# A decoder layer in one software pipeline: other places for two issues on SyncE and one step on TensorE

## The chip, the cores and the metric

One Trainium2 chip; the kernel runs on one of its cores. The core has TensorE (PE, matrix products and transposes), VectorE (DVE), ScalarE (ACT), GpSimd (POOL) and SyncE (SP), which here issues every transfer of the loop. The metric is the time of one execution on the device, in microseconds (us).

## The reference

A decoder layer in float32 over a batch of 16, with 256 tokens of 256 features, and a context of 256 tokens of 128 features for each. Three parts follow each other, each on a layer norm of the running sum:

```python
x = x + attn(layernorm(x))                 # one head; softmax over axis 1, the queries
x = x + xattn(layernorm(x), ctx, ctx)      # 16 heads of 16, softmax over keys, then @ Wo + bo
x = x + ffn(layernorm(x))                  # token-shift mix; sigmoid(xr Wr) * (relu(xk Wk)^2 Wv)
```

## The kernel before

Each of the 16 batch entries is one piece of work, called a batch here; tokens lie in two tiles of 128. A batch goes through a long row of steps on five engines. Matrix products are made from two parts of each operand, a rounded one and its remainder, three products each (`mm3`, L890), so a product of 256 x 256 is 12 matmuls.

The steps of the second part matter here. For a batch, PE makes the query and key products, then 16 products per batch for maxima (`max0` to `max15`, L995), which DVE reduces (L1174). PE turns the maxima into rows (`turn`, L980), DVE writes them to the tile mxT (L1171), and SP moves these as two rows into the query stack QX (`rows`, L516). With them the scores come out with their maxima subtracted, so `head0` of a batch (L1007) waits for that transfer. ScalarE takes the exponential of each head (L789; there are two score banks, so head h waits for exponential h-2), and PE weighs the values in four groups of four heads (`weigh0` to `weigh3`, L1022). ScalarE takes the sums out of the bank in two halves (L796), and SP sends each half through memory: it writes the output (`o_write0` and `o_write1`, L525), reads the denominators (`den_read`, L533) and the values (`val_read`, L544). DVE takes reciprocals (L1182), SP writes them (`rec_write`, L551) and reads them back spread over the features (`rec_read`, L558). POOL multiplies values and reciprocals (`divide`, L664), ScalarE copies the product to catT (`cat_hi`, L803), POOL makes the remainder (`cat_lo`, L668), and PE has the projection by Wo (`proj`, a product into the bank tailb, L890). DVE adds the residual (`projected`, L1189), takes the statistics of the third layer norm, applies it (`apply3`, L1122), and PE transposes the result (`h3T`, L898) for the feed-forward part.

All steps run as a software pipeline. For each engine there is a list that is worked off strictly in order: `FILL` for the beginning, `ORDER` for the loop, `DRAIN` for the end. `name@2` in ORDER is the step of the batch two before the newest one in that engine's pass. The loop runs over batches 8 to 15, two to a pass, four passes; the lists of FILL and DRAIN are written out. In a pass of PE, heads of one batch stand beside the projection of the batch before it, the maxima of the next one, and the first attention of the one after. In DVE's list the part around the projection reads:

```python
stats1@0 gT_lo@1 moments1@0 self_max@1 projected@4 stats3@4 moments3@4 k_lo@1 apply3@4 max_take0@2
max_take1@2 self_rec@1 pT_lo@1 max_take2@2 max_take3@2 mix0@4 max_take4@2 mix1@4 attended@1 max_take5@2
```

and in ScalarE's list

```python
exp0@2 exp1@2 cat_hi0@3 exp2@2 cat_hi1@3 exp3@2 v_take@0 exp4@2 exp5@2 self_exp@0 exp6@2 k_hi@0 exp7@2
```

SP clears the last row of the other query stack (`q_zero`, L494), which waits for the last score of the batch before (`score_filled`), and then goes on through its list.

Of the kernel before, what the change touches and what calls it, by code (L numbers as in the profile page):

```python
# [149 lines left out]

ORDER = {
    "sync": """
        load_c@1 o_write0@4 res_late@3 q_zero@2 load_x@0 den_read0@4 val_read0@4 o_write1@4 k_stack1@2
        rec_write0@4 den_read1@4 k_stack0@2 rec_write1@4 rec_read0@4 val_read1@4 rows@3 rec_read1@4 q_stack0@2
        q_stack1@2 store@5""",
    "gpsimd": """
        step@5 mix_lo0@5 mix_lo1@5 rstd2@2 act_sq@5 act_lo@5 divide0@4 last_sum@5 divide1@4 cat_lo0@4 cat_lo1@4
# [6 lines left out]
    "tensor": """  # L164
        head13@3 max5@2 out@1 head14@3 head15@3 max6@2 weigh2@3 weigh3@3 max7@2 max8@2 gate@4 max9@2 max10@2
        h2T@1 max11@2 key@4 max12@2 max13@2 qT@1 max14@2 max15@2 turn@2 hT@0 value@4 ctxT@0 gT@0 head0@2 head1@2
        v@0 head2@2 head3@2 t@0 head4@2 head5@2 proj@3 head6@2 kT@0 head7@2 weigh0@2 max0@1 head8@2 pT@0 max1@1
        head9@2 weigh1@2 h3T@3 head10@2 max2@1 max3@1 head11@2 vx@0 max4@1 head12@2""",
    "vector": """
        max_take7@3 max_take8@3 apply2@2 max_take9@3 rec0@4 max_take10@3 max_take11@3 h2T_lo@2 apply1@1  # L170
# [1114 lines left out]
```

## Time and profile before

| | |
|---|---|
| median of 3 runs | 616.21 us (612.34 to 617.45) |
| profiled execution: time | 617.66 us |
| profiled execution: span from the first to the last instruction | 615.9 us |
| PE busy | 541.4 us, 88% |
| DVE busy | 420.7 us, 68% |
| ACT busy | 337.4 us, 55% |
| POOL busy | 275.6 us, 45% |
| mean granted clock of PE | 0.975 |

Busy time leaves out register, branch, semaphore and issuing instructions. A row of the timeline gives start, busy time, engine, line, operation, the tile written and the tiles read, the count of merged instructions and, in brackets, the idle time of the engine before it and what released it. In the chain of waits each row is what released the next one, with the start and its time on the chain. Lines are those of the kernel; L890 and L898 are those of helpers, so the tiles tell the step.

### The profile page before, as it was taken

How to read it: one execution, taken by the hardware profiler on the slowest of the kernel's cores; microseconds unless marked ns; L12 is line 12 of the kernel's file. 1: busy time of each engine (PE TensorE's matmuls, PEld its weight loads, DVE VectorE, ACT ScalarE, POOL GpSimd, SP SyncE). 2: the span in 40 equal slices, each digit the busy share in tenths (PEclk: the TensorE clock that was granted, in tenths of full speed). 3: DMA queues.
4: the chain of work that ended last, by engine and by line, in shares of the span. 5: the costliest groups of instructions: out<-in, count | busy, mean ns of one | idle time of the engine just before them, and what ended most of it. 6: DMA issues, size and time to landing. Idle time of an engine off the chain costs nothing.

```text
span 615.9 us, 13557 instructions
## 1 busy us (share of the span) xinstructions
PE 541.4 (88%) x4327; PEld 447.0 (73%) x4327; DVE 420.7 (68%) x923; ACT 337.4 (55%) x684; POOL 275.6 (45%) x320
## 2 busy tenths in 40 slices
PE   6398997989998897989899999999898999798996
PEld 6385766777776777777687878787777686666785
DVE  4178594876968496867869696969695969563220
ACT  3251555638474564748384757566665657454511
POOL 5036113344553444526353636454545553525353
PEclk9699999998999899999999999999999999989999
DMA  4546536263546637273655555564737463711200
GB/s 122 103 92 110 77 87 115 70 129 83 115 78 132 122 99 121 70 133 87 121 116 98 112 121 104 126 108 113 121 103 119 109 95 89 115 42 55 97 26 18
DMA packets 74474, 60.88 MB, mean 99 GB/s; under 512 B 16033, under 2 KB 72385, under 8 KB 74433
## 3 DMA queue, kind: packets, MB, share of 16 engines
q1 hardware_dynamic: 74432, 60.36, 48.9%
q8 instruction: 23, 0.38, 0.3%
q14 instruction: 19, 0.15, 0.1%
HBM read 17.57 MB, written 12.85 MB: 49 GB/s over the span
## 4 chain that ended last, share of the span: by engine, by line
PE 43%; DMA 18%; SPq 14%; DVE 10%; issue 8%; POOL 3%; ACT 3%; POOLq 0%; DVEq 0%; ACTq 0%
PE work L890 11%; PE score L1007 9%; DMA hden<-o_dram 8%; PE tailb L890 7%; PE outb L1022 6%; PE max L995 4%; DVE mx L1174 4%; SPq L485 4%; DMA OR<-r_dram 3%; DMA QX<-mxT 3%; DMA cin<-in_ctx 2%; SPq L544 2%; PE work L898 2%; PE tailb L898 1%; SPq L551 1%
## 5 line engine op out<-in xcount | busy, mean ns | idle before, releaser
L1174 DVE TENSOR_REDUCE mx<-max 128x2 f32<-128x512 f32 x256 | 166.9, 681 | 15.1 <-PE max L995 12.7
L789 ACT ACTIVATE E<-score 128x512 f32<-128x512 f32 x256 | 144.6, 597 | 41.7 <-PE score L1007 38.7
L1007 PE MATMUL score<-QX,KX 128*128 128x256 f32 x512 | 98.9, 297 | 20.2 <-DMA QX<-mxT 11.9
L995 PE MATMUL max<-KX,QX 128*128 128x512 f32 x256 | 103.7, 441 | 7.3 <-DVE mx L1174 4.3
L1007 PEld LDWEIGHTS score<-QX,KX 128*128 128x128 f32 x512 | 79.0, 193 | 35.4 <-ACT E L789 15.6
L995 PEld LDWEIGHTS max<-KX,QX 128*128 128x128 f32 x256 | 45.5, 189 | 35.4 <-DVE mx L1174 23.7
L1022 PE MATMUL outb<-E,VX 128*32 128x256 f32 x1024 | 67.9, 392 | 0.0
L664 POOL TENSOR_TENSOR OD<-OD,OR 128x256 f32<-128x256 f32 x32 | 23.4, 732 | 80.4 <-DMA OR<-r_dram 52.1
L1022 PEld LDWEIGHTS outb<-E,VX 128*32 128x32 f32 x1024 | 28.0, 111 | 23.7 <-issue 6.2
L688 POOL TENSOR_TENSOR step<-act 128x512 f32<-128x512 f32 x16 | 16.7, 1042 | 63.0 <-ACT act L821 63.0
L1144 DVE TENSOR_REDUCE nmax<-work 128x2 f32<-128x512 f32 x15 | 10.4, 692 | 43.2 <-PE work L890 43.2
L638 POOL TENSOR_TENSOR V<-v_full,V 128x512 fp32r<-128x512 f32 x16 | 20.5, 1284 | 43.1 <-ACT V L775 34.8
L681 POOL TENSOR_TENSOR XR<-mixr,XR 128x512 fp32r<-128x512 f32 x16 | 20.8, 1297 | 34.4 <-ACT XR L812 20.1
L1189 DVE TENSOR_TENSOR x<-tailb,x1b_late 128x512 f32<-128x512 f32 x16 | 11.1, 692 | 35.7 <-PE tailb L890 35.7
L633 POOL TENSOR_TENSOR rs<-ve,half 128x2 f32<-128x2 f32 x48 | 33.4, 696 | 3.8
L1122 DVE SCALAR_TENSOR_TENSOR h<-x,mv,rs 128x256 f32<-128x256 f32 x64 | 31.4, 531 | 5.0 <-POOL rs L633 4.8
L890 PE MATMUL tailb<-w_wo,catT 128*128 128x256 f32 x192 | 29.1, 306 | 2.2 <-POOL catT L668 2.1
L631 POOL TENSOR_TENSOR ve<-mv,eps 128x2 f32<-128x2 f32 x48 | 9.5, 197 | 47.9 <-DVE mv L1115 47.8
L673 POOL TENSOR_TENSOR step<-h3T 128x512 f32<-128x512 f32 x16 | 16.7, 1041 | 30.3 <-ACT h3T L807 30.3
L890 PEld LDWEIGHTS tailb<-w_wo,catT 128*128 128x128 f32 x192 | 26.8, 212 | 3.1 <-issue 2.9
L890 PE MATMUL tailb<-w_wvf,KA 128*128 128x256 f32 x192 | 26.6, 288 | 2.5 <-POOL KA L693 2.5
L890 PE MATMUL work<-HT,w_m 128*128 128x256 f32 x180 | 25.1, 288 | 3.7 <-DVE HT L1131 3.5
(159 smaller groups left out, 1167.3 us busy)
## 6 DMA issues: line engine op xcount, KB each, us to landing
KX<-KS SPq DMA_DIRECT2D x96, 128.0 KB, 4.2
QX<-QS SPq DMA_DIRECT2D x96, 128.0 KB, 4.8
o_dram<-OU SPq DMA_DIRECT2D x32, 256.0 KB, 2.2
xin<-in_x SPq DMA_DIRECT2D x16, 256.0 KB, 2.8
x1b_late<-x1b SPq DMA_DIRECT2D x16, 256.0 KB, 2.3
OD<-o_dram SPq DMA_DIRECT2D x32, 128.0 KB
OR<-r_dram SPq DMA_DIRECT2D x32, 128.0 KB
out<-ff SPq DMA_DIRECT2D x16, 256.0 KB, 4.1
```

Source lines behind the costliest of these rows:

```text
L485: sp.dma_start(dst[row:row + DK, heads, :].bitcast(F32), parts[:, par, part, :].bitcast(F32)).then_inc(done, 16)
L633: pool.tensor_tensor(ln["rs"][:, :], ln["ve"][:, :], half[:, :], ALU.pow).then_inc(ln["s_rs"], 1)
L638: pool.tensor_tensor(parts[:, 1, :, :], full[:, :, :], parts[:, 0, :, :].bitcast(F32), ALU.subtract).then_inc(done, 1)
L664: pool.tensor_tensor(OD[:, t, :], OD[:, t, :], OR[:, t, :], ALU.mult).then_inc(cat_ready[t], 1)
L681: pool.tensor_tensor(parts[:, 1, :, :], full[:, :, :], parts[:, 0, :, :].bitcast(F32), ALU.subtract).then_inc(mix_lo[n], 1)
L789: act_e.activation(E[:, h % PB, :], scoreb[h % 2][:, :], ACT.Exp, scale=HEAD_SCALE).then_inc(exp_done, 1)
L890: ins = pe.matmul(dst, lhs[:, a, k, cols_l], rhs[:, b, k, cols_r], start=(k == 0 and i == 0), stop=(k == tiles - 1 and i == 2))
L995: ins = pe.matmul(max_bank(name)[:, :], QX[n][:, i, tile(t)], KX[n][:, i:H:HB, :], start=True, stop=True)
L1007: ins = pe.matmul(scoreb[h % 2][:, T * t:T * (t + 1)], KX[n][:, h, tile(t)], QX[n][:, h % HB, :], start=True, stop=True)
L1022: ins = pe.matmul(outb[VW * j:VW * (j + 1), T * (g % 2):T * (g % 2 + 1)], VX[n][:, t, h, :], E[:, h % PB, T * t:T * (t + 1)], start=(t == ...
L1122: ins = dve.scalar_tensor_tensor(out=ln["h"][:, t, :], in0=src[:, t, :], scalar=ln["mv"][:, t, 0:1], in1=ln["rs"][:, t:t + 1].to_broadcast ...
L1174: dve.tensor_reduce(mx[:, t, i:H:HB], max_bank(name)[:, :].rearrange("p (h k) -> p h k", h=2), AX.X, ALU.max).then_inc(max_taken, 1)
```

## The change

Only two lists of ORDER change. SP: `o_write1` stands in front of `val_read0`, `den_read1` in front of `rec_write0`, and `rows` in front of `rec_read0` and `val_read1`. PE: `proj` stands behind `weigh0`, and `max0` behind `head8` and `pT`, beside `max1`. FILL, DRAIN and the lists of the other engines stay.

```diff
     "sync": """
-        load_c@1 o_write0@4 res_late@3 q_zero@2 load_x@0 den_read0@4 val_read0@4 o_write1@4 k_stack1@2
-        rec_write0@4 den_read1@4 k_stack0@2 rec_write1@4 rec_read0@4 val_read1@4 rows@3 rec_read1@4 q_stack0@2
+        load_c@1 o_write0@4 res_late@3 q_zero@2 load_x@0 den_read0@4 o_write1@4 val_read0@4 k_stack1@2
+        den_read1@4 rec_write0@4 k_stack0@2 rec_write1@4 rows@3 rec_read0@4 val_read1@4 rec_read1@4 q_stack0@2
         q_stack1@2 store@5""",
     "tensor": """
-        v@0 head2@2 head3@2 t@0 head4@2 head5@2 proj@3 head6@2 kT@0 head7@2 weigh0@2 max0@1 head8@2 pT@0 max1@1
+        v@0 head2@2 head3@2 t@0 head4@2 head5@2 kT@0 head6@2 head7@2 weigh0@2 proj@3 head8@2 pT@0 max0@1 max1@1
```

On PE, in the first half of a pass of the loop, behind the first self-attention scores: `score` is a head (two matmuls each), `tailb<-w_wo,catT` the projection, `work<-CT,w_k` kT, `outb` the first weighing. Before:

```order
L1005 REGISTER_ALU
L1007 MATMUL score<-QX,KX 128x256 x2
L1029 REGISTER_ALU
L890 MATMUL tailb<-w_wo,catT 128x256 x12
L1005 REGISTER_ALU
L1007 MATMUL score<-QX,KX 128x256 x2
L927 REGISTER_ALU
L890 MATMUL work<-CT,w_k 128x256 x6
L1005 REGISTER_ALU
L1007 MATMUL score<-QX,KX 128x256 x2
L1018 REGISTER_ALU
L1022 MATMUL outb<-E,VX 32x256 x8
```

The same place of the changed kernel, from the step behind head 5 on:

```order
L927 REGISTER_ALU
L890 MATMUL work<-CT,w_k 128x256 x6
L1005 REGISTER_ALU
L1007 MATMUL score<-QX,KX 128x256 x2
L1005 REGISTER_ALU
L1007 MATMUL score<-QX,KX 128x256 x2
L1018 REGISTER_ALU
L1022 MATMUL outb<-E,VX 32x256 x8
L1029 REGISTER_ALU
L890 MATMUL tailb<-w_wo,catT 128x256 x12
```

The projection has moved behind kT, two heads and the weighing.

On SP, between the write of the second reciprocals (`r_dram<-hrec`) and the query stacks, before; `OR<-r_dram` is a read of reciprocals, `OD<-o_dram` one of values, `QX<-mxT` the rows of maxima:

```order
L551 DMA r_dram<-hrec 128x16
L429 ISA
L558 DMA OR<-r_dram 128x1x256
L429 ISA
L544 DMA OD<-o_dram 128x1x256
L429 ISA
L516 DMA QX<-mxT 2x8x256
L429 ISA
L558 DMA OR<-r_dram 128x1x256
```

And of the changed kernel:

```order
L551 DMA r_dram<-hrec 128x16
L429 ISA
L516 DMA QX<-mxT 2x8x256
L429 ISA
L558 DMA OR<-r_dram 128x1x256
L429 ISA
L544 DMA OD<-o_dram 128x1x256
L429 ISA
L558 DMA OR<-r_dram 128x1x256
```

The rows are issued two transfers sooner, and these two behind them.

## Rows read from the trace of the kernel before

**Rows 1.** The page's busy shares: busy us, share of the span, instructions.
```profile
PE 541.4 (88%) x4327; PEld 447.0 (73%) x4327; DVE 420.7 (68%) x923; ACT 337.4 (55%) x684; POOL 275.6 (45%) x320
```

**Rows 2.** The chain of waits, 373 to 406: start us, us, what.
```profile
373.60 0.73 PE score L1007 x4
...
378.11 1.41 PE tailb L890 x12
379.52 0.23 PE score L1007 x2
379.75 0.70 PE work L890 x6
...
380.69 1.00 PE outb L1022 x16
...
389.55 0.61 SPq L494
...
401.67 0.64 SPq L558
...
402.50 0.62 SPq L544
...
403.31 2.35 DMA QX<-mxT
```

**Rows 3.** Timeline of PE, first scores of five batches, h3T and gT.
```profile
274.20 0.74 PE L1007 MATMUL score<-QX,KX 128*128 128x256 f32 x4 [1.21 <-DMA QX<-mxT]
...
308.40 0.74 PE L1007 MATMUL score<-QX,KX 128*128 128x256 f32 x4 [1.97 <-DMA QX<-mxT]
...
384.19 0.66 PE L898 MATMUL tailb<-ident,h 128*128 128x128 f32 x4
...
402.98 1.67 PE L890 MATMUL work<-HT,w_m 128*128 128x256 f32 x12
405.79 0.74 PE L1007 MATMUL score<-QX,KX 128*128 128x256 f32 x4 [1.14 <-DMA QX<-mxT]
...
470.54 0.74 PE L1007 MATMUL score<-QX,KX 128*128 128x256 f32 x4 [1.37 <-DMA QX<-mxT]
...
502.88 0.64 PE L1007 MATMUL score<-QX,KX 128*128 128x256 f32 x4
```

**Rows 4.** Timeline of DVE, from the projection's sum to the last maxima.
```profile
379.73 0.69 DVE L1189 TENSOR_TENSOR x<-tailb,x1b_late 128x512 f32<-128x512 f32 x1 [0.73 <-PE tailb L890]
...
382.67 0.88 DVE L1122 SCALAR_TENSOR_TENSOR h<-x,mv,rs 128x256 f32<-128x256 f32 x2 [0.32 <-POOL rs L633]
...
389.08 0.88 DVE L1160 SCALAR_TENSOR_TENSOR x<-work,rden,xin 128x256 f32<-128x256 f32 x2 [0.17 <-PE work L890]
...
399.11 1.29 DVE L1174 TENSOR_REDUCE mx<-max 128x2 f32<-128x512 f32 x2 [0.28 <-PE max L995]
400.87 0.25 DVE L1182 RECIPROCAL hrec<-hden 128x16 f32<-128x16 f32 x1 [0.47 <-DMA hden<-o_dram]
```

**Rows 5.** Table of windows, the same stretch: busy us of each engine, clock, DMA.
```profile
core 0: us, PE busy (x) PEld busy (x) DVE busy (x) ACT busy (x) POOL busy (x), PEclk, DMA share, GB/s
379.73:400.40 20.67, 19.55 (x171) 15.12 (x169) 19.51 (x43) 13.99 (x28) 10.31 (x13) 1.00 0.46 110
```

**Rows 6.** Timeline of ACT: the second copy to catT, exponentials 4 and 5.
```profile
408.71 0.41 ACT L803 ACTIVATE catT<-OD 128x256 fp32r<-128x256 f32 x1
...
410.12 1.09 ACT L789 ACTIVATE E<-score 128x512 f32<-128x512 f32 x2
```

**Rows 7.** Timeline of POOL: the second product of two periods.
```profile
311.05 0.74 POOL L664 TENSOR_TENSOR OD<-OD,OR 128x256 f32<-128x256 f32 x1 [2.74 <-issue]
...
407.77 0.74 POOL L664 TENSOR_TENSOR OD<-OD,OR 128x256 f32<-128x256 f32 x1 [1.30 <-issue]
```

**Rows 8.** Timeline of SP: the second read of reciprocals of the same two periods.
```profile
305.85 0.60 SPq L558 DMA_DIRECT2D OR<-r_dram  x1
...
404.06 0.60 SPq L558 DMA_DIRECT2D OR<-r_dram  x1
```

## The prediction

> **What bounds the kernel now.** I read the page first, for the busy shares: TensorE (PE) 88%, VectorE (DVE) 68% [rows 1]. Those are means over the span; what a change in the loop is worth has to come from one period of the loop. So I then read the chain of waits over one such period [rows 2]. The reader is to see a closed round: PE's scores of a batch start at 373.60, the last of them releases SP's clearing of the row (L494) at 389.55, SP works through its list, issues two reads (L558 at 401.67, L544 at 402.50) and then the rows of maxima (L516) at 403.31; these land 2.35 us later, and the next batch's scores start at 405.79. One round is 405.79 - 373.60 = 32.2 us. PE's own rows [rows 3] say how much of it is really a wait: 1.14 us in front of the score at 405.79, released by the row transfer. Such a wait, 1.1 to 2.0 us, stands in front of each batch's first score in the loop but the last; four of these scores stand in the rows.
>
> Then I asked what comes next if that wait goes. The rows of DVE [rows 4] start with x (L1189), the sum that takes the projection, at 379.73, and end with the last pair of maxima at 399.11 + 1.29 = 400.40. The table of windows for just this stretch [rows 5] has DVE busy 19.51 of 20.67 us, and PE 19.55. So behind the projection's sum DVE has no slack to speak of: whatever delays that sum by 1 us delays the last maximum by about 1 us, and from there on the transposes and PE's next scores.
>
> **The change part by part.** *Rows in front of two reads.* The two reads cost SP 402.50 - 401.67 = 0.83 and 403.31 - 402.50 = 0.81 us [rows 2], so the rows go out 1.6 us earlier. The reads' total is the same, so the second read of reciprocals (L558 at 404.06, 14.5 us after L494 [rows 2, 8]) stays where it is counted from L494. Worth: at most PE's wait of 1.14, since gT (L890, start 402.98 [rows 3]) is a group of 12 products, 1.41 us on the chain [rows 2], and ends at 404.39.
>
> *Output write 1 in front of value read 0, denominator read 1 in front of reciprocal write 0.* Both move an issue by under 1 us. DVE's reciprocal at 400.87 waited 0.47 us for the denominators [rows 4], so this gives between 0 and 0.47 us to the maxima's transposed rows and HT behind it; I take 0.2, as the transfer of the write must land first. The value read that slips back has its product on Pool waiting for the reciprocals, which SP issues many entries later anyway; that cover gone, it would cost its 0.8.
>
> *The projection behind the first weighing.* On PE two heads (0.23 each; one of the two stands in the rows), kT (0.70) and the first weighing (1.00) [rows 2] now come ahead of it: 2.16 us later after the first score. PE's work is the same in sum, and max0 behind the head and pT costs nothing, since DVE takes it only after apply3 (L1122), much later. But DVE's sum, and all that is queued behind it in order (the statistics, KS, apply3, every maximum), starts 2.16 later. Cover would be DVE idle time; [rows 5] leaves 20.67 - 19.51 = 1.16, of which the 0.17 before x (L1160) is a wait for PE that goes, and the 0.32 before h (L1122) is the latency of the chain itself [rows 4]. Bounds: 0 if all were hidden, 2.16 if none; I take 2.16 less 0.17.
>
> PE feels it at h3T (L898), which needs apply3's result: apply3 ends at 382.67 + 0.88 = 383.55, 5.4 after the projection's start at 378.11, and h3T ran 6.1 after it, at 384.19 [rows 2 to 4]. Now the 2.16 of moved work no longer lies between, PE gets there 3.9 after the projection and waits some 1.6 us for DVE. From h3T to L494 it was 389.55 - 384.19 = 5.4; so L494 comes 5.5 + 5.4 = 10.9 after the projection.
>
> *The round as a sum.* From the projection to the next possible score: 404.39 - 378.11 = 26.3, less 0.17 and 0.2, is 25.9. From the score to the projection it was 378.11 - 373.60 = 4.5; with the moved work 6.7. That would be 32.6, if nothing else held PE up.
>
> *What is late next.* Something does. Pool's second product (L664) starts at 407.77 and takes 0.74, so it ends 408.51 - 389.55 = 19.0 after L494 [rows 2, 7]. The next score now comes 25.9 - 10.9 = 15.0 after L494 instead of 16.2, so that product ends 3.9 us after the score (408.51 - 405.79 = 2.7 before). On ScalarE its copy (L803) stands in the queue ahead of exponentials 3, 4 and 5: from that copy at 408.71 to the end of exponential 5 at 410.12 + 1.09 it is 2.5 us without a gap [rows 6]. So exponential 5 ends 6.4 after the score, and only then can head 7 (0.23) and the weighing (1.00) run ahead of the projection: 7.6. The round becomes 7.6 + 25.9 = **33.5 us**, against 32.2.
>
> In the slow early periods the second read of reciprocals took 311.05 - 305.85 = 5.2 us to the product, against 407.77 - 404.06 = 3.7 later [rows 7, 8]; I see three such in the loop. Each puts 1.5 us on top.
>
> *Sum.* The scores of seven batches, from 274.20 to 470.54 [rows 3], span six periods, 196.3 us. Now 6 x 33.5 = 201.0 (+4.7), and 2 slow landings among them, +3.0. Ahead of them, PE's order is still the old one while SP's is new: the score at 274.20 gains between its wait, 1.21 [rows 3], and the 1.6 of SP; -1.4. The last period in the loop, 470.54 to 502.88 [rows 3], does not wait for the rows at all; there the late projection costs 7.6 - 4.5 less 0.4, +2.7. The projection behind the score at 502.88 is still in the changed order, +2.0, and the drain that follows starts from DVE's maxima. In all -1.4 + 4.7 + 3.0 + 2.7 + 2.0 = +11.0, on the profiled execution's 617.7: 628.7. That execution lies 1.45 above the median of the runs, 616.2, so about **627**.
>
> **A rule weighed.** DVE's 19.51 of 20.67 us [rows 5] stand against a share of 68% in the span [rows 1]. The Trainium skill (Perfetto Trace Analysis, section Identifying the Most-Contended Engine) says to judge Vector by occupancy and to optimize the engine with the highest one first. Taken over the span that points to PE, and a wait of PE taken away would be pure gain, as in the first rival; taken over this stretch, the trace does not agree.
>
> **The rivals.** (1) *Faster: DVE catches up.* If the late sum were hidden, the rows' wait goes and nothing replaces it. Six waits between 1.14 and 1.97 [rows 3], 1.3 each as an estimate, and the 1.4 in front: 617.7 - 9.2 = 608.5, 607 by the median. For it: PE is the busiest engine and does wait there. Against it: DVE's 1.16 us of idle time in that stretch. It decides if DVE can absorb more than 1.1 us of the 2.16.
> (2) *About the same: only DVE's chain grows.* If the reciprocals arrive early enough not to hold the exponentials, the round is 32.6: 6 x 32.6 = 195.6 (-0.7), -1.4, then 2.16 - 0.4 = +1.8 and +2.0: +1.7, so 619.4, or 618 by the median. For it: fewer transfers stand between the denominators and the rows. Against: the read is issued no earlier, counted from L494.
> (3) *Slower still: every landing is slow.* Five more at 1.5: +7.4, 634.6 by the median. For it: it happened in three periods of this trace; against: it stopped there by itself.
> That the change does nothing is no rival: the order of both engines' instructions differs in the loop.
>
> **How the numbers follow.** The forecast (the projection's delay runs through DVE, and the copy holds the exponentials) gets 0.55, with a range of its own from 622 to 633; (1) 0.11, (2) 0.22, (3) 0.12. The range 612 to 636 leaves out (1) and the upper part of (3). What a measurement can tell from no change is about 1%, 610.0 to 622.4: faster 0.10 is (1) nearly whole; within 1% is (2) and a little of the forecast, 0.25; slower 0.65 is the rest.
>
> **What would show it.** In the changed profile, in mid-loop: the projection starts 7 to 8 us after the first score instead of 4.5; PE's wait for the row transfer at the first score is under 0.3; PE waits 1 to 2 us before h3T, released by DVE's h (L1122); DVE's wait before x (L1189) grows from 0.73 to 2 or more [rows 4]; ScalarE's copy waits for Pool's product in most periods; first score to first score is 33 to 34 us. The clock should stay at 2.4 GHz: it is granted in full (1.00) in the window above, with PE waiting over 1 us in each round [rows 3, 5]. If the round is under 32 us, the claim that DVE has no slack is wrong; if it is 32.6, only the step through ScalarE is.

## The result, and the profile after

The changed kernel takes 657.1 us (median; 647.7 to 661.1) beside 614.3 before: a ratio of 1.0692 with an interval of 1.0599 to 1.0784, slower by some 42 us. The forecast of 627 had the direction and a quarter of the size. The profiled execution took 657.34 us, its span is 655.5 us, its mean granted clock 0.950, against 617.66, 615.9 and 0.975. Some executions run slower at a lower granted clock (here the one of 661.1 us, at 0.944); ratios and intervals leave them out, medians do not.

The busy shares of the changed kernel, from its page, and three of the waits that grew, from the table of waits (who waited for whom, us in total, times, longest):

```profile
PE 559.4 (85%) x4327; PEld 459.8 (70%) x4327; DVE 416.3 (64%) x923; ACT 337.9 (52%) x684; POOL 275.4 (42%) x320
```

```profile
DVE x L1189 <- PE tailb L890: 87.9, 16, 10.1
ACT catT L803 <- POOL OD L664: 39.8, 18, 4.2
PEld score L1007 <- ACT E L789: 36.0, 33, 4.1
```

DVE, ACT and POOL are busy as long as before, to about 1% [rows 1]. PE is busy 18 us longer with the same 4327 matmuls. DVE waits 87.9 us for the projection, 35.7 before.

One period on PE, and the first scores that bound the sum of the prediction (timeline, the counterpart of [rows 3]):

```profile
270.30 0.64 PE L1007 MATMUL score<-QX,KX 128*128 128x256 f32 x4
...
348.82 0.63 PE L1007 MATMUL score<-QX,KX 128*128 128x256 f32 x4
...
356.00 0.50 PE L1007 MATMUL score<-QX,KX 128*128 128x256 f32 x2 [2.99 <-ACT E L789]
...
358.14 1.94 PE L1022 MATMUL outb<-E,VX 128*32 128x256 f32 x16
360.00 2.10 PE L890 MATMUL tailb<-w_wo,catT 128*128 128x256 f32 x12
...
366.11 0.63 PE L898 MATMUL tailb<-ident,h 128*128 128x128 f32 x4 [1.62 <-DVE h L1122]
...
388.41 0.64 PE L1007 MATMUL score<-QX,KX 128*128 128x256 f32 x4
...
500.93 0.64 PE L1007 MATMUL score<-QX,KX 128*128 128x256 f32 x4
...
539.51 0.64 PE L1007 MATMUL score<-QX,KX 128*128 128x256 f32 x4
```

The wait for the rows is gone: no first score of the loop waits. In its place PE waits 2.99 us at head 5 for an exponential and 1.62 us at h3T for DVE. The period is 388.41 - 348.82 = 39.6 us: 11.2 to the projection, 28.4 from there.

What held the exponential, on SP, POOL and ACT (timelines, the counterpart of [rows 6 to 8]):

```profile
333.49 0.61 SPq L494 DMA_DIRECT2D QX<-KX  x1
...
346.01 0.59 SPq L516 DMA_DIRECT2D QX<-mxT  x1
346.78 0.67 SPq L558 DMA_DIRECT2D OR<-r_dram  x1
347.63 0.59 SPq L544 DMA_DIRECT2D OD<-o_dram  x1
348.39 0.57 SPq L558 DMA_DIRECT2D OR<-r_dram  x1
```

```profile
354.29 0.72 POOL L664 TENSOR_TENSOR OD<-OD,OR 128x256 f32<-128x256 f32 x1 [2.54 <-issue]
```

```profile
355.04 0.42 ACT L803 ACTIVATE catT<-OD 128x256 fp32r<-128x256 f32 x1 [3.30 <-POOL OD L664]
...
356.32 1.09 ACT L789 ACTIVATE E<-score 128x512 f32<-128x512 f32 x2
```

The second read of reciprocals is issued 14.9 us after L494, as the forecast had it (14.5), but the product starts 5.9 us later instead of 3.7. The copy waits 3.3 us for it, with exponentials 3 to 5 queued behind.

The product needs two reads, the values (L544, issued 347.63) and the reciprocals (L558, issued 348.39). The chain of waits shows when the values landed:

```profile
347.63 4.59 DMA OD<-o_dram
352.22 2.06 issue
354.29 0.73 POOL OD L664
```

The values are there at 352.22, and the product starts 2.06 us later (`issue` is time for which this view names no releaser). The trace's semaphore counts name the other read: the last part of the second reciprocals' read arrives at 354.16. So it is in the seven loop periods from 270 on, in every kernel of this document: the product starts 0.1 to 0.3 us behind that arrival, and the values are there 1.5 us or more before it. From the issue of this read to the product it is 4.5 to 6.8 us in the changed kernel, 5.6 on average; in the same periods of the kernel before 3.6 to 5.2, 4.1 on average.

DVE, and the granted clock in windows of 2 us (the counterpart of [rows 4, 5]; the column after POOL is the clock):

```profile
362.14 0.69 DVE L1189 TENSOR_TENSOR x<-tailb,x1b_late 128x512 f32<-128x512 f32 x1 [8.43 <-PE tailb L890]
...
372.60 0.88 DVE L1160 SCALAR_TENSOR_TENSOR x<-work,rden,xin 128x256 f32<-128x256 f32 x2 [1.38 <-PE work L890]
...
384.80 0.25 DVE L1182 RECIPROCAL hrec<-hden 128x16 f32<-128x16 f32 x1 [0.88 <-DMA hden<-o_dram]
```

```profile
core 0: us, PE busy (x) PEld busy (x) DVE busy (x) ACT busy (x) POOL busy (x), PEclk, DMA share, GB/s
...
354.00:356.00 2.00, 0.00 (x1) 0.00 (x1) 0.00 (x0) 0.96 (x3) 1.71 (x3) 1.00 1.19 137
356.00:358.00 2.00, 2.00 (x12) 1.72 (x12) 0.00 (x0) 2.00 (x6) 2.00 (x3) 0.89 0.91 190
358.00:360.00 2.00, 2.00 (x17) 0.60 (x16) 0.00 (x0) 2.00 (x7) 1.71 (x3) 0.50 0.09 27
...
368.00:370.00 2.00, 2.00 (x10) 1.90 (x10) 2.00 (x5) 1.19 (x2) 0.49 (x1) 0.50 0.00 0
```

PE idles through 354 to 356, and soon after it comes back the clock is at 0.50 (0.89 in the window from 356, 0.50 in the next), the level of 1.2 GHz: the weighing takes 1.94 us where it took 1.00 [rows 2], the projection 2.10. It idles again before 366.11, and 368 to 370 is at 0.50 too; DVE then waits 1.38 us for PE's products, where it waited 0.17 [rows 4]. The Trainium skill (TensorE: Matmul & The Clock Gate, Part 1: The HAM clock gate) says that the clock has only these two levels and follows how busy PE has been of late. The rows agree: both windows at 0.50 lie behind such an idle stretch.

### The profile page after: what moved, and what is told of

Its sections match the earlier page's. It is cut to its first block, busy times and chain, and to the rows that moved or that the text cites. A ratio compares the mean times of both kernels' runs of the same rounds, so it can differ in the third digit from the quotient of the medians.

```text
span 655.5 us, 13557 instructions
## 1 busy us (share of the span) xinstructions
PE 559.4 (85%) x4327; PEld 459.8 (70%) x4327; DVE 416.3 (64%) x923; ACT 337.9 (52%) x684; POOL 275.4 (42%) x320
## 4 chain that ended last, share of the span: by engine, by line
PE 41%; DMA 19%; DVE 12%; SPq 10%; issue 9%; POOL 5%; ACT 4%; POOLq 0%; DVEq 0%; ACTq 0%
PE work L890 10%; DMA hden<-o_dram 8%; PE score L1007 8%; PE outb L1022 8%; PE tailb L890 7%; DMA OR<-r_dram 5%; PE max L995 4%; DVE mx L1174 4%; SPq L485 4%; DMA OD<-o_dram 2%; DMA cin<-in_ctx 2%; DVE h L1122 2%; PE tailb L898 1%; DVE st L1106 1%; ACT E L789 1%
## 5 line engine op out<-in xcount | busy, mean ns | idle before, releaser
L1007 PE MATMUL score<-QX,KX 128*128 128x256 f32 x512 | 103.4, 309 | 29.7 <-ACT E L789 27.0
L1007 PEld LDWEIGHTS score<-QX,KX 128*128 128x128 f32 x512 | 83.0, 204 | 44.5 <-ACT E L789 36.0
L995 PE MATMUL max<-KX,QX 128*128 128x512 f32 x256 | 105.1, 448 | 8.1 <-DVE mx L1174 4.3
L1022 PE MATMUL outb<-E,VX 128*32 128x256 f32 x1024 | 70.9, 405 | 0.0
L1189 DVE TENSOR_TENSOR x<-tailb,x1b_late 128x512 f32<-128x512 f32 x16 | 11.1, 692 | 87.9 <-PE tailb L890 87.9
L803 ACT ACTIVATE catT<-OD 128x256 fp32r<-128x256 f32 x32 | 13.4, 417 | 39.9 <-POOL OD L664 39.8
```

What stands on the lines that cost most here:

```text
L995: ins = pe.matmul(max_bank(name)[:, :], QX[n][:, i, tile(t)], KX[n][:, i:H:HB, :], start=True, stop=True)
L1007: ins = pe.matmul(scoreb[h % 2][:, T * t:T * (t + 1)], KX[n][:, h, tile(t)], QX[n][:, h % HB, :], start=True, stop=True)
L1022: ins = pe.matmul(outb[VW * j:VW * (j + 1), T * (g % 2):T * (g % 2 + 1)], VX[n][:, t, h, :], E[:, h % PB, T * t:T * (t + 1)], start=(t == ...
```

## The experiments

The table has means over eight periods of each profiled execution: from the nine first scores and projections on PE's timeline (for the changed kernel 235.75 to 539.51, so 37.97 us a period; the first of the eight still has PE's old order), and the waits in the brackets of the first score and of the second copy. The ratio is to the kernel before on the same chip. The last four kernels below are told in the text alone.

| kernel | median us | ratio [interval] | score to projection | projection to score | wait for rows | copy waits |
|---|---|---|---|---|---|---|
| before | 612.7 to 617.7 | 1 | 4.6 | 28.2 | 1.4 | 0.4 |
| changed | 657.1 | 1.069 [1.060, 1.078] | 10.5 | 27.5 | 0 | 3.1 |
| SyncE's part alone | 633.5 | see text | 6.8 | 27.9 | 0 | 2.5 |
| rows alone | 631.0 | 1.028 [1.021, 1.036] | 7.1 | 28.1 | 0 | 2.8 |
| TensorE's part alone | 636.5 | 1.030 [1.018, 1.042] | 7.1 | 28.1 | 1.4 | 0.3 |
| half of that way | 627.7 | 1.017 [1.011, 1.023] | 6.3 | 28.3 | 1.9 | 0.2 |
| changed, copy later | 630.4 | 1.025 [1.017, 1.034] | 7.4 | 26.9 | 0 | 1.0 |
| changed, PE kept busy | 645.2 | 1.048 [1.040, 1.056] | 9.7 | 26.8 | 0 | 3.1 |
| changed, values read early | 632.9 | 1.033 [1.026, 1.040] | 7.5 | 27.5 | 0.5 | 1.0 |
| changed, both repairs | 634.5 | 1.026 [1.018, 1.034] | 6.9 | 28.1 | 0.8 | 0.4 |

**SyncE's part alone.** The lines of the change for `sync`, with PE's list as before.

> Only SP's part of the change; PE's order is that of before. Theory A (the second product of POOL comes late against the scores, its copy on ScalarE holds exponential 3 and so PE, whose clock then falls to 1.2 GHz): the scores start earlier against SP's list here too, so the copy should wait 2 to 4 us in most loop periods, the projection starts 7 to 8 us after the first score, a period is 35 to 37 us and the time 630 to 645 us. Theory B (the late place of the projection, through DVE, is what costs): SP's part only takes away PE's wait for the rows, a period is 31 us and the time 603 to 612 us.

The median is 633.5 us; its two quicker runs took 622.5 and 630.1 beside 615.7 before, too few for a ratio. Slower, as theory A said, though 7 to 14 us by these two and not 15 to 29; theory B, in which this part is a gain, falls. PE's timeline:

```profile
347.41 0.80 PE L1007 MATMUL score<-QX,KX 128*128 128x256 f32 x2 [3.07 <-ACT E L789]
348.00 2.83 PE L890 MATMUL tailb<-w_wo,catT 128*128 128x256 f32 x12
```

The wait for rows is gone here too, and a longer one at head 5 stands in its place; the projection behind it takes 2.83 us instead of 1.57, as the granted clock is 0.50 from 346.4 to 353.2.

**The rows alone.** The kernel before, with

```diff
-... rec_write1@4 rec_read0@4 val_read1@4 rows@3 rec_read1@4
+... rec_write1@4 rows@3 rec_read0@4 val_read1@4 rec_read1@4
```

> The kernel before, of which only the rows of maxima are moved: in front of the first reciprocals' read and the values' second read, as the change has them; output write 1, the second read of denominators and PE stay as before. Theory A: the rows carry the whole cost of SyncE's part, since they put both reads 0.8 us later and next to the query stack, so that ScalarE's copy waits 2 to 3.4 us for Pool's product in every period, as with SyncE's part alone: 628 to 640 us. Theory B: output write 1 ahead of the values' first read costs part of it, by putting divide 0 and Pool's whole queue later; then the rows alone give 612 to 624 us.

631.0 us: theory A. One issue moved past two reads costs 2.8%; the places of output write 1 and of the denominators' read are not needed to explain SyncE's part. The second reciprocals' read, now 0.76 us behind the values' read instead of 1.56, lands 4.1 to 6.8 us after its issue, and PE idles at head 5 for 1.3 to 4.0 us.

**TensorE's part alone, and half of the way.** The lines of the change for `tensor`, with SP's list as before. In the second kernel the projection moves back by kT and one head only:

```diff
-... head4@2 head5@2 proj@3 head6@2 kT@0 head7@2 weigh0@2 max0@1 ...
+... head4@2 head5@2 kT@0 head6@2 proj@3 head7@2 weigh0@2 max0@1 ...
```

> Only PE's part of the change; SP's order is that of before. Theory A: the rows still come behind the two reads, so the scores start late enough for the copy not to wait in the later periods; what is left is the projection's delay through DVE: a period of 33 to 34 us, 620 to 632 us. Theory B: nearly the whole loss, 645 to 660 us, as the projection stands where it stands in the changed kernel.

> The kernel before, with the projection moved back by kT and one head only, some 0.93 us of TensorE's work of the 2.16 us of the change; SyncE as before. TensorE's part alone, the whole way, took 636.5 us, or 2.35 us more per period. Theory A: VectorE's queue behind the projection's sum has no slack, so a part of the way costs a part: 0.9 to 1.2 us in each of 8 periods, 619 to 625 us. Theory B: what cost was the weighing and the exponentials ahead of the projection (it then stands behind exponential 5 and the bank's evictions), so a short way costs next to nothing: 612 to 617 us.

636.5 us for the whole way lies above theory A's range and below theory B's. The half way costs 1.7%, 10.6 us or 1.3 us a period for 0.93 us of moved work; its time is above theory A's range, and theory B falls. By these figures both cost more than what was moved (the whole way 2.3 us a period for 2.16), but the intervals reach down to it. PE's timeline of the half way, and windows of it:

```profile
375.52 0.74 PE L1007 MATMUL score<-QX,KX 128*128 128x256 f32 x4 [1.86 <-DMA QX<-mxT]
376.10 2.68 PE L890 MATMUL work<-w_wva,HT 128*128 128x256 f32 x12
```

```profile
375.00:377.00 2.00, 1.48 (x9) 1.49 (x10) 0.17 (x3) 0.86 (x2) 0.50 (x1) 0.80 0.89 184
377.00:379.00 2.00, 2.00 (x12) 2.00 (x11) 0.00 (x0) 0.53 (x2) 1.01 (x2) 0.50 1.16 128
```

DVE gets the sum later, so the maxima and the rows are later by as much, and PE, whose work has not grown, waits more: 1.9 us where it was 1.14 [rows 3]. From the projection to the next score it is still 28.3 us on average, 28.2 before: none of the delay was taken up on the way. Behind the longer wait the clock is 0.50, and a product takes 2.68 us where it took 1.59 in the kernel before. In the kernel before, 406 to 408, the same place is granted 1.00. The length of one wait does not decide it alone: there a wait of 1.97 us, at 308.40 [rows 3], was followed by 1.00 as well (308.40 to 313.32). So a delay of the sum goes through in full, as the forecast said, and the clock puts something on top. In the whole way 0.50 follows two of the first scores, which waited 1.75 and 2.03 us; behind h3T, where PE waits 1.6 to 1.8 us in each of seven periods, it stays at 1.00.

**The whole change, with the copy later.** On ScalarE:

```diff
-exp0@2 exp1@2 cat_hi0@3 exp2@2 cat_hi1@3 exp3@2 v_take@0 exp4@2 exp5@2 self_exp@0 ...
+exp0@2 exp1@2 cat_hi0@3 exp2@2 exp3@2 v_take@0 exp4@2 exp5@2 cat_hi1@3 self_exp@0 ...
```

> The whole change, and ScalarE's second copy to catT moved from in front of exponential 3 to behind exponential 5, so that late reciprocals or values can hold only the projection. Theory A: heads 5 to 7 and the weighing run on at 2.4 GHz, the projection waits for catT some 7 to 8 us after the first score, a period is 33 to 35 us and the time 620 to 636 us. Theory B: the projection is as late as before this edit, so 645 to 660 us.

630.4 us: theory A. With the exponentials free of the late product, some 27 of the 42 us go: 4.4 points of the 6.9% (1.069 to 1.025), and the clock falls less. PE's timeline:

```profile
350.80 1.66 PE L890 MATMUL tailb<-w_wo,catT 128*128 128x256 f32 x12 [0.75 <-POOL catT L668]
...
356.46 0.63 PE L898 MATMUL tailb<-ident,h 128*128 128x128 f32 x4 [0.72 <-DVE h L1122]
...
377.29 0.64 PE L1007 MATMUL score<-QX,KX 128*128 128x256 f32 x4
```

From the projection to the next score it is now 26.5 us, near the 25.9 of the forecast, and the granted clock of this stretch is 1.00 (0.92 in the changed kernel, 360.00 to 388.41).

**The whole change, with PE kept busy.** 24 matmuls without use stand in front of head 5 and 10 in front of h3T, where PE waits:

```diff
-... head4@2 head5@2 kT@0 ... weigh1@2 h3T@3 ...
+... head4@2 fill24@3 head5@2 kT@0 ... weigh1@2 pad10@3 h3T@3 ...
```

> The whole change, and products without use on PE (24 in front of head 5, 10 in front of h3T, into the projection's bank while it is free), so that PE does not idle there and its clock can stay up; nothing waits on them. If the half clock after the wait is a part of the loss (Theory A): the clock stays at 1.00 behind head 5, the heads, kT, the weighing and the projection take 0.23, 0.7, 1.0 and 1.4 us again instead of up to 0.5, 1.3, 1.9 and 1.9, a period is 3 us shorter, 632 to 642 us. If the clock is only a sign of the waiting and something else sets the period: no change, 650 to 660 us.

645.2 us, between the two ranges: 2.1 points of ratio, some 13 us. The late copy is still there (3.1 us a period), but the work behind it runs at full clock:

```profile
389.49 0.50 PE L1007 MATMUL score<-QX,KX 128*128 128x256 f32 x2 [0.83 <-ACT E L789]
...
391.39 1.07 PE L1022 MATMUL outb<-E,VX 128*32 128x256 f32 x16
392.39 1.68 PE L890 MATMUL tailb<-w_wo,catT 128*128 128x256 f32 x12
```

So the clock, by itself, is worth about a third of the loss, as far as this run tells. The matmuls without use take time too, so this is rather a lower figure.

**The whole change, with the values' second read early.** On SP:

```diff
-... den_read1@4 rec_write0@4 k_stack0@2 rec_write1@4 rows@3 rec_read0@4 val_read1@4 rec_read1@4 ...
+... den_read1@4 val_read1@4 rec_write0@4 k_stack0@2 rec_write1@4 rows@3 rec_read0@4 rec_read1@4 ...
```

> The whole change, with the values' second read (L544) moved up behind the second read of denominators, out of the row of transfers that follows the last row of maxima. In the changed kernel Pool's second product ends 5.9, 6.8 and 4.5 us after the second reciprocals' read is issued (348.39 to 354.29, 387.99 to 394.77, 428.55 to 433.00), and it needs that read and the values' read both. Theory A: the values' read, 0.76 us ahead of the other and of four times its size or more, is the one that lands last. Then the product comes 3 to 4 us after the reciprocals' read is issued, ScalarE's copy waits 1.5 to 2.5 us less in each of about 7 periods, and the time falls to 635 to 645 us. Theory B: the reciprocals' read lands last by itself, since its packets stand among those of the query stack. Then the product still comes 5 to 7 us after the issue, the read is only 0.8 us earlier on its queue, and the time is 648 to 656 us.

632.9 us, a little under theory A's range. SP and POOL:

```profile
366.45 0.63 SPq L544 DMA_DIRECT2D OD<-o_dram  x1
...
371.24 0.34 SPq L551 DMA_DIRECT2D r_dram<-hrec  x1
371.76 0.59 SPq L516 DMA_DIRECT2D QX<-mxT  x1
...
375.34 0.59 SPq L558 DMA_DIRECT2D OR<-r_dram  x1
```

```profile
378.30 0.74 POOL L664 TENSOR_TENSOR OD<-OD,OR 128x256 f32<-128x256 f32 x1 [0.42 <-issue]
```

The second reciprocals' read is issued at 375.34 and the product follows 3.0 us behind it, not 5.9, as theory A had it. But its reason, that the values land last, is not what the traces show: in the changed kernel they were there 1.9 us before the reciprocals (352.22 and 354.16). Nor does theory B hold, in which the reciprocals' read is slow by itself. It landed last and late, and without the values' read close in front of it, it lands 2.7 to 3.4 us after its issue in those seven periods. Nor is the values' read larger, as the expectation had it: both are 128 KB. Whether it is that read itself, or the closer row of reads in front of the query stack, is not separated here.

**Both repairs together**, the copy later and the values' read early.

> The whole change with both repairs: the copy of the second half behind exponential 5 on ScalarE (alone 630.4 us) and the values' second read behind the second read of denominators (alone 632.9 us). Theory A: both take away the same loss, the copy that waits for a late product in front of the exponentials; what is left is the projection's later place, so the projection starts 6.7 to 6.9 us after the first score, and the time is 622 to 628 us. Theory B: they take away two losses, one through ScalarE and one through the transfers, and add: 606 to 618 us.

634.5 us. They do not add, so both take away the same loss, as theory A has it; its 622 to 628 was not reached all the same. The projection comes at 6.9 us as expected, but the wait for the rows is back:

```profile
344.81 0.74 PE L1007 MATMUL score<-QX,KX 128*128 128x256 f32 x4 [0.79 <-DMA QX<-mxT]
```

SP issued these rows at 341.05, 3.8 us before that score; in the changed kernel 2.8 us were enough without a wait. By the semaphore counts they land 3.7 us after their issue, 2.0 in the changed kernel: the moved read stands ahead of them on the same queue.

**The whole change, with the copy later and VectorE's eviction of k ahead of the sum.** As the copy later, and for DVE

```diff
-... self_max@1 projected@4 stats3@4 moments3@4 k_lo@1 apply3@4 ...
+... self_max@1 k_lo@1 projected@4 stats3@4 moments3@4 apply3@4 ...
```

> The whole change with ScalarE's copy of the second half behind exponential 5 (as in the run of that edit alone, 630.4 us), and with VectorE's eviction of k (k_lo) moved from behind the third moments to ahead of the sum of the projection, where VectorE waits. Theory A: the part that is left of the loss, some 15 us, is VectorE's queue between the sum and the last maxima, so that each of about 8 periods ends earlier by what k_lo took there, 0.7 to 0.9 us: 622 to 626 us. Theory B: what is left is TensorE's clock or the transfers, and VectorE has slack: 629 to 632 us.

630.6 us (ratio 1.027 [1.020, 1.034]), the time of theory B, but not for its reason. DVE, from this kernel:

```profile
351.48 0.68 DVE L1189 TENSOR_TENSOR x<-tailb,x1b_late 128x512 f32<-128x512 f32 x1
...
354.41 0.88 DVE L1122 SCALAR_TENSOR_TENSOR h<-x,mv,rs 128x256 f32<-128x256 f32 x2 [1.08 <-POOL rs L633]
```

Without that eviction DVE waits 1.08 us for Pool's rstd instead of 0.32: the 0.84 us of k had filled a wait that is there anyway. From the sum to apply3 it takes 2.9 us without it, and 2.9 with it in the kernel with the copy later. A busy DVE is not everywhere a chain: a later sum goes through, but work taken out behind it need not make anything earlier.

**Can the gain be had without the loss?** Three kernels with PE's old order, as against the kernel before:

```diff
-... den_read1@4 k_stack0@2 rec_write1@4 rec_read0@4 val_read1@4 rows@3 rec_read1@4 ...
+... den_read1@4 val_read1@4 k_stack0@2 rec_read0@4 rec_write1@4 rows@3 rec_read1@4 ...
+... den_read1@4 val_read1@4 k_stack0@2 rec_write1@4 rows@3 rec_read0@4 rec_read1@4 ...
+... den_read1@4 val_read1@4 k_stack0@2 rec_write1@4 rec_read0@4 rows@3 rec_read1@4 ...
```

> TensorE's order of the kernel before. On SyncE the values' second read goes right behind the second read of denominators, and the first reciprocals' read ahead of reciprocal write 1: both into the stretch in which SyncE waits for VectorE. Behind reciprocal write 1 then come the rows and the second reciprocals' read at once, each some 1.6 us earlier than in the kernel before. Theory A: the later of rows and Pool's second product sets the period, and the landing is no slower when two reads less stand ahead of it: PE's wait for the rows (1.1 us and up to 2) goes, the copy waits for nothing, the period falls by 0.7 to 1.5 us, and the time is 602 to 610 us. Theory B: the second reciprocals' read lands late wherever it stands within some 2 us of the query stack, and the copy waits 1 to 3 us: 616 to 630 us.

> TensorE's order of the kernel before. On SyncE the values' second read goes right behind the second read of denominators (as in the run of the whole change with that edit, 632.9 us), and the rows go right behind reciprocal write 1, with both reciprocal reads behind them. Theory A: what SyncE's part of the change costs is the values' second read next to the query stack; without that, the rows are 1.6 us earlier for PE and the second product stays within some 0.6 us of its place, so the time falls below the kernel before: 603 to 611 us. Theory B: reciprocal write 1 lands 4 us after its issue instead of 1.7 to 2.3, since the key stack and the values are still ahead of it (3.9 to 4.3 in the last batch of runs), so the second read of reciprocals is held back 1 us and more, and the copy waits: 613 to 622 us.

> The kernel before with one move: the values' second read from in front of the rows to right behind the second read of denominators. The rows are one issue (0.8 us) earlier behind the first read of reciprocals. Theory A: PE's wait for the rows falls from 1.2 to some 0.4 us in each period and the product is no later: 604 to 611 us. Theory B: the write of the second reciprocals lands later behind the moved read, and what the rows gain the copy loses: 612 to 618 us.

The first: 616.6 us, 1.0075 [1.0043, 1.0107], theory B. The second: 613.1, 0.9943 [0.9909, 0.9977]. The third, one move alone: 612.6, 0.9938 [0.9903, 0.9972] (both beside 617.7). The last two are faster than both kernels, by 0.6%, but lie in the ranges of their theories B; the first sees theory A fail. SP and PE of the third:

```profile
394.67 0.34 SPq L551 DMA_DIRECT2D r_dram<-hrec  x1
395.19 0.65 SPq L558 DMA_DIRECT2D OR<-r_dram  x1
396.01 0.59 SPq L516 DMA_DIRECT2D QX<-mxT  x1
398.22 0.62 SPq L558 DMA_DIRECT2D OR<-r_dram  x1
```

```profile
398.75 0.74 PE L1007 MATMUL score<-QX,KX 128*128 128x256 f32 x4 [0.59 <-DMA QX<-mxT]
```

The rows are earlier on the queue, and PE waits 0.8 us on average instead of 1.4. But the second reciprocal read now starts 3.6 us after reciprocal write 1, 2.9 before (401.15 to 404.06 there), since it waits for that write, and the copy waits 0.8 us instead of 0.4. Much of what is won at the rows is lost at the copy. Its profiled period is no shorter (32.9 us), so that the 0.6% rests on the runs.

## Why the prediction was wrong, point by point

The sum of the prediction beside the same terms in the changed trace, all from first scores (six periods are 500.93 - 270.30 = 230.6 us, before 196.3):

| term | predicted | measured |
|---|---|---|
| ahead of the second first score | -1.4 | -3.9 |
| six periods | +4.7 +3.0 | +34.3 |
| last period in the loop | +2.7 | +6.2 |
| behind the last first score | +2.0 | +3.0 |
| sum | +11.0 | +39.6 |

Of the -3.9, 2.5 lie ahead of the loop: the first score of the batch that comes two before the one at 270.30 starts at 199.66 us, 202.14 before, in lists that the change leaves alone. They are the luck of the execution; the rest is the -1.4. The miss is in the period: 38.4 us on average against the 33.5 of the prediction, or 34.0 with its two slow landings.

*Rows in front of two reads.* The issue 1.6 us earlier and the end of PE's wait came as predicted. "The second read of reciprocals stays where it is counted from L494" was right for its issue (14.9 against 14.5 us). **The first step that failed is the landing behind it**: the product's end was put 19.0 us after L494 with 3.7 us from the issue of that read to the product, and 5.2 in two periods only. It is 5.6 us on average, the product ends 354.29 + 0.72 - 333.49 = 21.5 us after L494, and the copy waits 1.7 us or more in every loop period but the last. The forecast let the landing stay where the issue stays. But the read of the values, 128 KB, now stands 0.76 us in front of this one, 1.56 before, with the rows no longer between. The run with the rows alone has the late landing too, and with the early values, where that read is out of the way, it is 2.7 to 3.4 us. A part stays open: with SP's old order the landing grew as well when PE's alone was changed, from 4.0 us on average to 4.6 (whole way) and 4.9 (half way). The rival that had every landing slow (634.6 us, a chance of 0.12) described this part; even so most landings were longer than the slow ones of before.

*Output write 1 and denominators.* The gain of 0.2 did not come: DVE's second reciprocal waits 0.6 us for the denominators on average in these seven periods, in both kernels (0.88 in the row above, 0.47 in [rows 4]).

*The projection behind the weighing.* "2.16 less 0.17" through DVE was right in mechanism; the half way confirms it. So was the wait of 1.6 us at h3T (1.62). With the clock kept out, in the run with the copy later, the stretch behind the projection is 26.5 us against the 25.9 predicted.

*What is late next.* The place was right: copy, exponentials 3 to 5, head 5. From the copy to the end of exponential 5 it is 356.32 + 1.09 - 355.04 = 2.4 us (predicted 2.5). But the copy starts 6.2 us after the score, not 3.9, and from exponential 5 to the projection it takes 2.6 us instead of 1.2, at half clock. With the 28.4 instead of 25.9 us behind the projection, these are the 6.1 us by which the period of 39.6 us exceeds the forecast's 33.5.

*"The clock should stay at 2.4 GHz."* **This is the second step that failed.** It was argued from one wait per period that had left the clock at 1.00; the forecast itself brought in two others, 1.6 us at h3T and the stop at the exponentials, and let them cost nothing but their length. Behind them the clock fell: from the first score to the projection it is granted 0.76 to 0.89 in six of the eight periods, and these take 37.3 to 40.7 us; the other two are at 1.00 throughout, as all eight periods of the kernel before are, and take 34.5. One of them still has PE's old order; the other, 429.14 to 463.68, has a copy that waits 1.70 us, the shortest of the seven waits from 270 on: near the forecast's 33.5 where its premise holds. The waits at head 5 in those six are 2.4 to 3.9 us, 1.4 in the one at 1.00. Keeping PE busy gives back some 13 us. So one cost leads to the next: a late copy makes an idle stretch, the clock is halved behind it, and the sum comes later than any term had it. The rows alone cost 2.8 points and TensorE's part alone 3.0, together 5.8 of the 6.9; that the two parts make each other worse is not shown.

*The rivals.* DVE catching up (607) is refuted by the half way. Only DVE's chain growing (618) is nearest to TensorE's part alone; that kept the wait for the rows, had the half clock in two of its periods, and took 636.5.

## What to carry to other kernels

When an issue is moved past transfers on a shared queue, ask what then stands right in front of the others, and count to their landing, not to their issue: here the rows won 1.6 us of issue, and a read that was issued on time landed 1.5 us later on average. A new wait of PE on the path that sets the end should be priced at more than its length: here waits of 2.4 to 3.9 us at head 5 were followed by work at half clock in six periods of seven, and that took a third of the loss. The length of one wait does not tell it: 1.6 to 1.8 us at h3T left the clock at 1.00 in TensorE's part alone. A copy that waits at the head of an in-order queue charges its wait to all that is behind it, so a late operand is best taken by a step that stands behind the work PE needs.

## What the runs showed of the hardware

A small write through memory lands late when larger transfers are still ahead of it. The issues of the same step, the second reciprocals' write, in the windows 400 to 409 of the kernel before and 370 to 380 of the kernel with the values read early (transfer, count, KB each, us from issue to landing):

```profile
r_dram<-hrec SPq DMA_DIRECT2D x1, 8.0 KB, 1.7
```

```profile
r_dram<-hrec SPq DMA_DIRECT2D x1, 8.0 KB, 4.1
```

The same 8 KB take 1.7 us in the one and 4.1 us in the other. Three stack transfers of 128 KB each were issued 2 to 4 us ahead of both; in the second a value read of 128 KB stands in front of these. The Trainium skill (DMA: Bandwidth & Descriptors, section Queues, rings and completion order) says that each DMA engine takes the descriptors of a queue in their order, and SP's transfers are one queue; the two rows agree. In the kernel before with the values' read moved and nothing else, the same write takes 3.5 us (394.67 to 398.20), and SP issues the second reciprocals' read at 398.22, right behind that landing. It is what kept the early reads from paying in full: a place in SP's idle time is not idle on the DMA engines.

Over the seven loop periods from 270 on, all fourteen kernels of this document agree. The write averages 1.9 to 2.3 us in the nine in which the values' second read stands behind it, and 3.7 to 4.2 us in the five in which it stands ahead. The second reciprocals' read, 128 KB, averages 4.9 to 5.5 us from issue to landing in the six in which the values' read is issued 0.76 us ahead of it, 4.0 to 4.9 in the three with 1.56 us, and 3.1 to 3.7 in the five with 6.8 us or more.
